# Linear attention in a fused block: the output product of a tile moved one pipeline step later

## The edit

`output(c)` moves from lag 3 to a new lag `AT_OUT = 4`, and on TensorE to a place between `wo` and `project`. The lags of `wo`, the layer norm of the routed tokens, logits, routing and queue grow by one. On TensorE `turn_xf` of even index moves ahead of `cumulate`. On ScalarE the copy to `o_hi` moves ahead of the copies of the projection; on VectorE `output_low` moves ahead of `features`. The state gets three buffers, and its copy waits for an output that is one tile older.

```diff
-        cx_sb = lay(2, CT, DH)
+        cx_sb = lay(3, CT, DH)
-        AT_SCORES, AT_WO, AT_QK, AT_XF, AT_CUM, AT_LOGITS, AT_ROUTE, AT_QUEUE = 3, 4, 2, 5, 1, 6, 7, 8
+        AT_SCORES, AT_OUT, AT_WO, AT_QK, AT_XF, AT_CUM, AT_LOGITS, AT_ROUTE, AT_QUEUE = 3, 4, 5, 2, 6, 1, 7, 8, 9
...
                 if tile_at(step, AT_WO) is not None:
                     wo(step - AT_WO)
+                if tile_at(step, AT_OUT) is not None:
+                    output(step - AT_OUT)
                 if step < NT:
                     project(step)
...
+                group = routed_at(step, AT_XF)
+                if group is not None:
+                    turn_xf(2 * group, step)
                 if tile_at(step, AT_CUM) is not None:
                     cumulate(step - AT_CUM)
                 if tile_at(step, AT_QK) is not None:
                     turn_qk(step - AT_QK)
-                group = routed_at(step, AT_XF)
-                if group is not None:
-                    turn_xf(2 * group, step)
-                if c is not None:
-                    output(c)
                 if group is not None:
                     turn_xf(2 * group + 1, step)
...
             def keep_state(c):
                 act.wait_ge(cx_done, c + 1)
-                if c >= 1:
-                    act.wait_ge(o_done, c)
+                if c >= 2:
+                    act.wait_ge(o_done, c - 1)
...
+                c = tile_at(step, AT_OUT)
+                if c is not None:
+                    act.wait_ge(o_done, c + 1)
+                    if c >= 2:
+                        act.wait_ge(p_done, c - 1)
+                    nc.scalar.activation(o_hi[:, c % 2], ps[:, OUT_BANK, 0:C].rearrange("p (c n) -> p c n", c=CT),
+                                         ACT.Copy).then_inc(o_kept, 1)
                 t = tile_at(step, 0)
...
-                c = tile_at(step, AT_SCORES)
-                if c is not None:
-                    act.wait_ge(o_done, c + 1)
-                    if c >= 2:
-                        act.wait_ge(p_done, c - 1)
-                    nc.scalar.activation(o_hi[:, c % 2], ps[:, OUT_BANK, 0:C].rearrange("p (c n) -> p c n", c=CT),
-                                         ACT.Copy).then_inc(o_kept, 1)
...
                 if step + 1 < NT:
                     turned_low(step + 1)
+                if tile_at(step, AT_OUT) is not None:
+                    output_low(step - AT_OUT)
                 if step < NT:
                     features(step)
...
                     residual(step - AT_WO)
-                if tile_at(step, AT_SCORES) is not None:
-                    output_low(step - AT_SCORES)
```

More of the change, by code:

```diff
@@ L1438, in output @@
                             h = slice(r * DH, (r + 1) * DH)
-                            pe.matmul(ps[h, OUT_BANK, d], cx_sb[h, (c - 1) % 2, ct], qk_cm[h, c % 2, ct],
+                            pe.matmul(ps[h, OUT_BANK, d], cx_sb[h, (c - 1) % 3, ct], qk_cm[h, c % 2, ct],
                                       start=True, stop=False, skip_group_check=True)
@@ L1552, in keep_state @@
                 act.wait_ge(cx_done, c + 1)
-                if c >= 1:
-                    act.wait_ge(o_done, c)
-                nc.scalar.activation(cx_sb[:, c % 2], ps[:, STATE_BANK, 0:CT * DH].rearrange("p (c n) -> p c n", c=CT),
+                if c >= 2:
+                    act.wait_ge(o_done, c - 1)
+                nc.scalar.activation(cx_sb[:, c % 3], ps[:, STATE_BANK, 0:CT * DH].rearrange("p (c n) -> p c n", c=CT),
                                      ACT.Copy).then_inc(cx_kept, 1)
```

## The computation

```python
q = softmax(mh(x @ Wq.T)); k = elu(mh(x @ Wk.T)) + 1; v = mh(x @ Wv.T)   # 8 heads of 32
k_cumsum = cumsum(k, axis=tokens)
context = cumsum(einsum('bhnd,bhne->bhnde', k, v), axis=tokens) / (k_cumsum[..., None] + EPS)
attn = einsum('bhnd,bhnde->bhne', q, context)
t = t + attn @ Wo.T + bo
```

## Baseline

| what | value |
|---|---|
| time, median of 3 runs | 1223.95 us (1221.34 to 1226.43) |
| the profiled execution: its time / its span | 1221.66 us / 1219.9 us |
| busy over the span: PE, DVE, ACT, POOL | 90%, 84%, 77%, 11% |
| first and last mask of the stage (L1629) start at | 1015.4 us, 1137.1 us |

### Profiler output for the unedited kernel

How to read it: one execution, slowest core, us unless ns; L and a number is a source line. 1 busy time by engine, 2 the same in 40 slices (tenths; PEclk the granted TensorE clock), 3 DMA queues, 4 the chain that set the end, 5 groups by cost and what they waited for, 6 DMA issues and landing times. The chain is left out here.

```text
span 1219.9 us, 24276 instructions
## 1 busy us (share of the span) xinstructions
PE 1101.7 (90%) x9912; PEld 479.7 (39%) x9912; DVE 1022.1 (84%) x1324; ACT 936.6 (77%) x1120; POOL 133.9 (11%) x102
## 2 busy tenths in 40 slices
PE   5359999999999999999999999999899978988563
PEld 3212222332332323323233233232488866766343
DVE  7779999999999999999999999999455558888443
ACT  3659999999999999999999999999745533554321
POOL 0010110101101101011011010100000021022152
PEclk9579999999999999999999999999899999999677
DMA  3161010110101101101011010500000010002044
GB/s 111 45 231 30 6 36 1 36 35 2 36 1 36 36 2 36 35 2 36 2 35 36 1 36 15 174 2 1 1 1 1 1 69 1 2 19 101 16 124 159
DMA packets 25516, 47.29 MB, mean 39 GB/s; under 512 B 5188, under 2 KB 13073, under 8 KB 24511
## 3 DMA queue, kind: packets, MB, share of 16 engines
q1 hardware_dynamic: 23680, 42.50, 11.7%
q0 software_dynamic: 1728, 3.25, 0.8%
HBM read 35.12 MB, written 12.10 MB: 39 GB/s over the span
## 5 line engine op out<-in xcount | busy, mean ns | idle before, releaser
L878 DVE SCALAR_TENSOR_TENSOR front_arena<-t_tm,cols_sb 128x1024 f32<-128x1024 f32 x512 | 641.4, 1297 | 9.6 <-PEq L806 9.1
L824 PE MATMUL ps<-front_arena,pbw_sb 64*64 64x512 f32 x4096 | 483.8, 601 | 14.2 <-DVE front_arena L887 10.4
L920 ACT ACTIVATE front_arena<-ps,cols_sb 128x1024 f32<-128x1024 f32 x384 | 421.3, 1121 | 38.8 <-PE ps L824 38.8
L824 PEld LDWEIGHTS ps<-front_arena,pbw_sb 64*64 64x64 f32 x4096 | 135.8, 132 | 355.9 <-ACT front_arena L920 222.3
L844 PE MATMUL ps<-front_arena,pbw_sb 128*32 128x512 f32 x2048 | 246.1, 598 | 0.0
L908 ACT ACTIVATE front_arena<-front_arena 128x1024 f32<-128x1024 f32 x224 | 237.8, 1062 | 8.8 <-DVE front_arena L878 8.8
L920 ACT ACTIVATE front_arena<-ps,pb_merged 128x1024 f32<-128x1024 f32 x128 | 145.0, 1133 | 0.0
L790 POOL TENSOR_SCALAR t_tm<-t_tm,negs 128x1024 f32<-128x1024 f32 x15 | 69.1, 4610 | 629.2 <-DMA t_tm<-log_offsets 629.1
L887 DVE TENSOR_SCALAR front_arena<-front_arena 128x1024 f32<-128x1024 f32 x160 | 109.1, 682 | 0.0
L844 PEld LDWEIGHTS ps<-front_arena,pbw_sb 128*32 128x32 f32 x2048 | 53.4, 109 | 128.6 <-issue 78.6
L831 PE MATMUL ps<-yp,alpha 64*64 64x512 bf16 x512 | 50.7, 376 | 0.0
(11 more groups left out here) (257 smaller groups left out, 1211.7 us busy)
## 6 DMA issues: line engine op xcount, KB each, us to landing
t_tm<-log_offsets SPq DMA_DIRECT2D x64, 256.0 KB, 4.7
expert_in<-front_arena SPq DMA_DIRECT2D x4, 514.0 KB
tail_arena<-expert_in SPq DMA_DIRECT2D x16, 128.5 KB, 2.2
x_cm<-in_x_cm SPq DMA_DIRECT2D x2, 1024.0 KB, 6.2
mlp_w_sb<-in_mlp_t SPq DMA_DIRECT2D x2, 1024.0 KB, 7.5
ew_a_sb<-in_ew_t SPq DMA_DIRECT2D x1, 2048.0 KB, 13.1
token_out<-front_arena SPq DMA_DIRECT2D x4, 512.0 KB
mlp_w_sb<-in_ew_t SPq DMA_DIRECT2D x1, 2048.0 KB, 7.3
```

Source lines behind the costliest of these rows:

```text
L824: last = pe.matmul(ps[i * HID:(i + 1) * HID, bank(s) + j, :], w2[r], h1[r, i * IB:(i + 1) * IB], start=True, stop=not merged(s))
L878: nc.vector.scalar_tensor_tensor(z1[:, s % Z_RING], tab[b][0][:, f, :].unsqueeze(1).to_broadcast([P, W, W]), cols[:, C_W1:C_W1 + 1], tab[b ...
L920: nc.scalar.activation(h2[:, s % H2_RING].rearrange("p j n -> p (j n)"), ps[:, bank(s):bank(s) + 2, :].rearrange("p a n -> p (a n)"), ACT. ...
```

## Expected

The prediction took TensorE and VectorE to limit the linear-attention stage in turns. It summed -7.6 us of mask waits, +8 of copy waits and +1 of drain to about +1.4 us: 1225 us, range 1215 to 1233.

## Measured

About level: a run takes 0.39% more time than it did.

| | before | with the change |
|---|---|---|
| time, median (lowest to highest) | 1225.0 us (1221.34 to 1227.91) | 1229.35 us (1225.91 to 1234.39) |
| ratio | | 1.0039, 95% interval 1.0029 to 1.0050 |
| the profiled execution: time / span | 1221.66 / 1219.9 us | 1229.91 / 1228.1 us |

The account below looks back on a forecast made before the run.

Parts of the forecast that it names:

- no change that matters: Whole kernel: 1225 us, about +1.4 us; chance 0.5 for a time within 0.5% of before.
- the sum: Linear-attention stage: -7.6 us of mask waits, +8 us of copy waits, +1 us of drain, so about +1.4 us.
- The output has no wait of its own in front of the projection, and much of the projection's wait for the mask goes: TensorE before each projection: 1.4 us of output matmuls fill the gap, removing most of 7.6 us over 11 steps.
- The step of 7.3 us: Linear-attention stage, scores to scores (1103.53 to 1110.81): taken as a short step with little mask wait; mean 8.1 us.
- ScalarE's copy of the transposes becomes a wait of 0.7 us in each step, 8 us in all: TensorE before the next scores: 0.7 us new waiting per step, less in two routed-token steps; 8 us over 11 steps.
- The deeper pipeline costs about 1 us: Drain: one step more depth adds an estimated 1 us, somewhat under the 1.4 us of one output.
- The other side: Linear-attention steps: VectorE ends each last, copy costs nothing, 7.6 and 2 us go; about 1215 us, no separate chance given.
- The opposite way: Linear-attention stage: long steps keep 6 of the 7.6 us wait for the mask; 1231 us, no separate chance given.

## Looking back

### Why the kernel became slower, and what the prediction had right and wrong

The main cause: moving the output matmuls (the product of q with the state, and of the masked scores with v) in front of the next projection uncovered ScalarE's copies. The output had stood between the transposes of q and k and the next scores, and between the two transposes of routed tokens; without it TensorE waited 6.8 us in nine steps for the copy of q and k (0.78 us each) and 2.5 us for the other. With the depth of the change but the output in its old place, these two waits were 0.7 us together, the steps took 92.8 us instead of 96.5, and the kernel 1.0014 of the time before instead of 1.0039. When the output projection was put into the gap, the waits for the q and k copy fell to 0.8 us and a short step (one without work on routed tokens) from 7.86 to 7.16 us. The second cause is a longer end of the pipeline behind the last projection, 45.1 us instead of 41.7.

The forecast was a loss of 1.4 us, to 1225 us in a range of 1215 to 1233, with "no change that matters" as the likeliest; it came to 1229.35, slower by 0.39%, a loss of 4.8 us. The range held, and the size of the loss did not follow from the sum. Point by point:

- **The output has no wait of its own in front of the projection, and much of the projection's wait for the mask goes.** Right in kind, too large in size: this is the term that failed. The sum took off the whole 7.6 us. Over the stretch from the second mask of the stage to the last projection the wait fell from 6.7 to 1.8 us, so 4.9 went. And what a filled wait saved did not stay saved: with the 1.4 us of output ahead of it, the projection of a short step started 1.2 us after the mask was through instead of 0.3, and VectorE's wait for the projection rose from 3.7 to 7.8 us in all. The prediction had said itself that short steps have little of this wait, and then did not carry that into the sum: they had 0.36 us each, and got 0.78 us for the copy in its place, which is why they went from 7.4 to 7.86 us. The step of 7.3 us from which it argued was none of them: its masks lie 8.9 us apart.
- **ScalarE's copy of the transposes becomes a wait of 0.7 us in each step, 8 us in all.** Right in kind and near in size: 0.78 us, 6.8 us in nine steps. The prediction expected the two steps with transposes of routed tokens to be cheaper; there the wait moved to the second transpose (2.5 us in two steps). Together 9.3 us.
- **The deeper pipeline costs about 1 us.** The net is right by luck, as its parts were not seen. With the depth alone the steps with a projection took 2.3 us less, as one step's share of output and routing falls behind the last projection, and the drain, from the last projection to the last token index, 3.2 us more: 0.9 us. In the changed kernel the last tile's output stands behind the output, copy, subtraction and output projection of the tile before it, which starts it 4.7 us after its mask where it was 0.6 us before. With the outputs of the last three tiles made in the step of their scores, the drain of the changed kernel was 42.7 us instead of 45.1.
- **The other side: VectorE ends each step last, so that the copy costs nothing.** Refuted. VectorE is busy 88% of the time in these steps in the kernel before (83.76 of 95 us), and still a short step of the changed kernel shrank by 0.7 us when only TensorE's order changed. At 7.16 us it does come near VectorE's 6.94 us of work in it.
- **The opposite way: the long steps keep most of their wait for the mask, 1231 us.** The time came nearest to this, by another mechanism. Of the wait for the mask 1.8 us were left, in two places.

Put together, against the kernel that is one step deeper with the output in its old place: the wait for the mask fell by 4.3 us (6.1 to 1.8), the two copies' waits grew by 8.6 us (0.7 to 9.3), and the depth costs 0.9 us. That is +5.2 us, against 4.8 measured and 4.9 in the two stretches of the trace (1.5 us more up to the last projection, 3.5 us more behind it, before rounding). That it fits so well is in part luck. One step of the stage took 8.22 us at a granted clock of 1.00 in the changed kernel and 9.85 us at 0.83 in the deeper one (9.84 us at 0.83 in the kernel before). Over all other steps up to the last projection the change lost 5.4 us to the deeper kernel, against 4.3 us of waits. At the same clock the place of the output would have cost about 1.6 us more than the traces show, by this estimate. The gap that the output filled may have paid in clock as well as in waiting: in the six kernels whose clock fell in that step, TensorE had stood still for 1.99 to 2.31 us ahead of its projection, in the two others for 1.50 us. No run tested this by itself.

The Trainium skill, page "Perfetto Trace Analysis", section "Optimization Strategy", says to look for the gaps on the engine in question and to find whose semaphore ended each, and that a gap which repeats can mean too little memory for the next tile. The gap of 0.78 us did repeat, nine times; here it came from the order of the work, since it was left in one place only, with the same buffers, when another piece of work was put into it.

What was shown: the copy as the cause of the longer steps, by an edit that covers it (7.86 to 7.16 us a short step) and one that leaves the output in place (7.43); the queueing of the last tile as a cause of the longer drain, by one that undoes it. With both undone, while the deeper pipeline stayed, the kernel took 1.0000 of the time before (0.9984 to 1.0017). Less firm is how the 4.8 us split in measured time, as the ratio with the copy covered alone is 1.0024 (1.0006 to 1.0042) and overlaps that of the change.

### What to carry to other kernels

Before moving a block of work into a gap, ask what it covers where it stands: the 1.4 us of output hid a copy of 0.6 us with its hand-overs, twice in some steps. Fill the new gap with another block that has all its inputs, and judge the end of a software pipeline apart from its steps: a tile deeper shortens the steps' stretch and lengthens the drain, and an order that is good in full steps (the output projection last) can put the last tile behind something slow when the steps are nearly empty.

### What the runs showed of the hardware that was not expected

The granted clock differed between executions in the same piece of the program. With the last three outputs moved, the clock table of the profiled execution shows half the full 2.4 GHz at the first step of the stage with scores; columns are the stretch, its length, busy time and instructions of PE, PEld, DVE, ACT and POOL, the granted clock, the DMA share and GB/s:

```profile
1015.00:1020.00 5.00, 3.34 (x46) 2.32 (x44) 4.15 (x9) 2.19 (x7) 0.79 (x2) 0.98 0.00 0
1020.00:1025.00 5.00, 4.26 (x13) 3.72 (x14) 2.95 (x5) 0.30 (x2) 0.00 (x0) 0.50 0.00 0
```

In the profiled execution of the kernel with the same edit and the output projection moved, the same piece ran at full clock:

```profile
1011.00:1016.00 5.00, 3.51 (x24) 2.80 (x26) 4.75 (x10) 1.94 (x6) 0.74 (x1) 1.00 0.01 2
1016.00:1026.00 10.00, 7.99 (x111) 6.29 (x111) 8.30 (x11) 3.49 (x10) 1.45 (x2) 1.00 0.01 2
```

The step took 9.4 us in the one and 6.7 us in the other. In both, TensorE had been busy for about 70% of the 5 us ahead of it (3.34 and 3.51 us). That is 2.8 us more with the clock as the only difference seen, more than half of what the whole change cost, and the reason to compare stretches at the same clock and not single spans.

The same holds for the step in which the clock differs later in the stage. In six of the eight traces the granted clock went to half there, during a wait of TensorE for the mask of 1.99 to 2.31 us or within 0.7 us after it. How much time it cost differed for the same order of work: with the output projection behind the transposes in every step the mean granted clock of the step was 0.83 in one trace and 0.70 in the other, and it took 9.95 and 11.20 us.

It also shows in the times without a profile. The twelve executions of the kernel with the output projection moved in every step are seven from 1223.06 to 1227.20 us at a mean granted clock of 0.953 to 0.955, and five from 1230.67 to 1232.88 us at 0.942 to 0.947; the other variants have four or five of their twelve in such a second group. The median of twelve then lies near the edge between the groups, and a difference of 0.001 between two variants' ratios says little. Within the first groups the medians are 1225.4 us with the depth alone, 1224.8 us with the output projection moved in projection steps only, and 1222.5 us with the last three outputs a step earlier as well.
